# Two changes in a hybrid layer stack: the delta rule's block inverses and the linear attention's denominators

### What is the reference?

```python
# linear attention, 16 heads of 8, over all tokens
S = b[..., None, None] * S + pkt[..., :, None] * vt[..., None, :]
z = b[..., None] * z + pkt
num = jnp.einsum('bhd,bhde->bhe', pqt, S)
den = jnp.einsum('bhd,bhd->bh', pqt, z) + EPS
out = num / den[..., None]
...
# delta rule, 4 heads of 32, chunks of C = 64 tokens
A0 = -jnp.where(strict, jnp.einsum('bnid,bnjd->bnij', wk, wk) * L[:, None], 0.0)
A = jnp.linalg.inv(eye - A0)
intra = jnp.where(strict, jnp.einsum('bnid,bnjd->bnij', rk, wk) * L[:, None], 0.0)
def step(S, inp):
    v_corr = A_i @ v_i
    wk_corr = A_i @ wk_i
    v_new = v_corr - wk_corr @ S
    o_i = rkg_i @ S + intra_i @ v_new
    S = gamma_C * S + wkg_i @ v_new
return out + (alpha * o) @ Wr.T
```

### Which lines change?

In the linear attention the denominators are multiplied the other way round, `sq` as the stationary operand and 16 columns of `pick` as the moving one, so that 4 x 16 columns leave per round. They are inverted as such, spread by ScalarE over the 8 columns of each head, and turned back to rows by TensorE. ScalarE copies the numerators to SBUF. GpSimd takes the sum of the rotated queries and keys (`rotated`) for rounds 1 to 3.

In the delta rule each level keeps the inverse so far and the transposed factor side by side (`pair`, 96 columns a head). One product multiplies both by the level's factor, one more squares into the next factor, which VectorE masks and ScalarE copies. Two tiles go in turn in place of four, and the Gram matrices of the next pair are made along the way. The last chain covers two tiles. The outputs are produced transposed, and projection and residual move into the same stage; `dro` and 48 of 112 warming products go.

```diff
-                    nc.vector.tensor_scalar(den[:, :], den_y_ps[:, :], 1e-6, None, ALU.add).then_inc(S("den"), 1)
...
-                    nc.vector.reciprocal(rden[:, :], den[:, :]).then_inc(S("rden"), 1)
...
-                    tt(attn[:, :], num_ps[:, :], rden[:, :], ALU.mult).then_inc(S("attn"), 1)
+                    for i in range(TC):
+                        mm = nc.tensor.matmul(den_y_ps[:, i * HEADS:(i + 1) * HEADS], sq[:, n % SQS, i * P:(i + 1) * P],
+                                              pick[:, D, 0:P:D], start=True, stop=True)
...
+                    nc.vector.reciprocal(rden[:, :, :], den[:, :, :]).then_inc(S("rden"), 1)
...
+                    nc.scalar.activation(spread[:, :, :, :], rden[:, :, :].unsqueeze(3).to_broadcast([P, TC, HEADS, D]),
+                                         ACT.Copy).then_inc(S("spread"), 1)
...
+                        mm = nc.tensor.matmul(den_y_ps[:, i * P:(i + 1) * P], spread[:, i, :, :].rearrange("p h e -> p (h e)"),
+                                              G["ident"][:, :], start=True, stop=True)
...
+                    tt(attn[:, :], numer[:, :], den_y_ps[:, :], ALU.mult).then_inc(S("attn"), 1)
...
-                        if c + 1 < NC and e == 4:
-                            rotated(c + 1)
+                    pool.tensor_tensor(qk[:, :, :], rot[:, 0:4:2, :], rot[:, 1:4:2, :], ALU.add).then_inc(S("rotated"), 1)
...
-    GROUP = 4
-    WARM_FIRST, WARM = 64, 16
+    PAIR = 2
+    WARM_FIRST = 64
...
-                    mm = both(first[n], mt[n], A[n])
...
-                    if s < LEVELS - 1:
-                        both(first[n], AT[n], ma[n])
-                    mm = both(second[n], ma[n], AT[n])
...
+                    if s < LEVELS - 2:
+                        mm = both(pairs[n][:, :, 0:WIDE], now, two)
+                    elif s < LEVELS - 1:
+                        mm = both(pairs[n][:, :, 0:D], now, two[:, :, 0:D])
+                    else:
+                        pe.wait_ge(R("blocks"), t + 1)
+                        mm = both(squares[n], now, inverse_blocks[n])
+                    mm.then_inc(R("a"), 1)
+                    if s < LEVELS - 1:
+                        if s == 0 and g:
+                            pe.wait_ge(R("nwk"), t - PAIR + 1)
+                        both(squares[n], two[:, :, transposed], now).then_inc(R("b"), 1)
...
+                        nc.scalar.activation(pair[n][(s + 1) % 2][:, :, :], pairs[n][:, :, 0:WIDE], ACT.Copy).then_inc(R("pair"), 1)
...
-                tt(ma[n][:, :, :], first[n], halves[:, s, :].unsqueeze(1).to_broadcast([P, H, HALF]), ALU.mult).then_inc(R("ma"), 1)
...
-                        tt(A[n][:, :, :], A[n][:, :, :], first[n], ALU.subtract).then_inc(R("A"), 1)
-                    tt(AT[n][:, :, :], AT[n][:, :, :], second[n], ALU.subtract).then_inc(R("AT"), 1)
+                        tt(factor[n][:, :, :], squares[n], signed[:, s, :].unsqueeze(1).to_broadcast([P, H, HALF]),
+                           ALU.mult).then_inc(R("factor"), 1)
...
-                    tt(added[:, :], ds[c % 2][:, 0:P], blk[:, :], ALU.mult).then_inc(R("added"), 1)
+                    for h in range(H):
+                        mm = nc.tensor.matmul(ds[head(h), head(h)], wkg[rows(q), t, head(h)], vn[t % 2][rows(q), head(h)], start=True, stop=True)
...
+                    nc.tensor.matmul(z, ot[t % 2][:, :], wr[:, :], start=True, stop=True).then_inc(R("z"), 1)
```

More of the change, by code:

```diff
@@ L583, in _ @@
                         states(c, e)
-                        if c and e == 1:
+                        if c and e == 0:
+                            denominators(c - 1)
+                        if c and e == 2:
                             quotients(c - 1)
@@ L632, in _ @@
                             to_stream(c - 2)
+                        if c + 1 < NC and e == 3:
+                            rotated(c + 1)
                     if c:
@@ L1929, in _ @@
                     decayed(NC - 1)
[L1931 to L1977, removed]
@@ L1980, in state_chain @@
-def state_chain(nc, G, rkT, vwk, wkg, rkg, upper, nlower, nupper, halves, eye, hmask, blk, gC, out):
+        state_chain(nc, G, rkT, vwk, wkg, rkg, upper, nlower, signed, blocks, eye, eye_quarter, hmask, gC, alpha, wr)
+def state_chain(nc, G, rkT, vwk, wkg, rkg, upper, nlower, signed, blocks, eye, eye_quarter, hmask, gC, alpha, wr):
     H, D, LEVELS = 4, 32, 6
     HALF = P // 2
-    GROUP = 4
-    WARM_FIRST, WARM = 64, 16
-    GROUPS, SLOTS = NT // GROUP, 2 * GROUP
-    ident, identb = G["ident"], G["identb"]
-    with Stage(nc, "drr") as R:
[L1993 to L1996, removed]
+    PAIR = 2
+    WARM_FIRST = 64
+    GROUPS, SLOTS, INTRA = NT // PAIR, 2 * PAIR, 3 * PAIR
+    WIDE = D + HALF
+    X, U, ident, identb = G["X"], G["U"], G["ident"], G["identb"]
+    with Stage(nc, "drr") as R:
+        square = lambda name, count: [R.sb(f"{name}{n}", [P, H, HALF]) for n in range(count)]
+        first_factor = square("first_factor", SLOTS)
+        factor, inverse_blocks, inverse = (square(name, PAIR) for name in ("factor", "inverse_blocks", "inverse"))
+        first_pair = [R.sb(f"first_pair{n}", [P, H, WIDE]) for n in range(SLOTS)]
+        pair = [[R.sb(f"pair{n}_{k}", [P, H, WIDE]) for k in range(2)] for n in range(PAIR)]
+        intra = square("intra", INTRA)
@@ L2007, in state_chain @@
-        rows = lambda q: slice(HALF * q, HALF * (q + 1))
-        count = lambda g, s, n: ((LEVELS - 1) * g + s - 1) * GROUP + n + 1
-        count_A = lambda g, s, n: ((LEVELS - 2) * g + s - 1) * GROUP + n + 1
-        along = lambda g, s: [2 * GROUP * (g - 1) + 2 * (s - 1) + n for n in range(2)] if g and s < LEVELS - 1 else []
+        ot = [R.sb(f"ot{n}", [P, P]) for n in range(2)]
+        xu = R.sb("xu", [P, NT, P])
+        state = R.sb("state", [P, P])
+        wkm = [R.sb(f"wkm{n}", [P, H, P + 1]) for n in range(2)]
@@ new lines, in state_chain @@
+        pairs = [x[:, :].rearrange("p (h j) -> p h j", h=H) for x in wide]
+        ws, ds = step[:, 0:P], step[:, P:2 * P]
+        rows = lambda q: slice(HALF * q, HALF * (q + 1))
+        head = lambda h: slice(D * h, D * (h + 1))
+        transposed = slice(D, WIDE)
+        count_a = lambda g, s, n: (LEVELS * g + s) * PAIR + n + 1
+        count_b = lambda g, s, n: ((LEVELS - 1) * g + s) * PAIR + n + 1
+        count_pair = lambda g, s, n: ((LEVELS - 2) * g + s) * PAIR + n + 1
+        BEGIN = {(0, 1): 0, (1, 1): 1, (2, 1): 2, (3, 1): 3}
@@ new lines, in _ @@
+                heads_apart(1)
+                identity = eye_quarter[:, :].unsqueeze(1).to_broadcast([P, H, D])
+                for n in range(SLOTS):
+                    pool.tensor_tensor(first_pair[n][:, :, 0:D], identity, identity, ALU.mult).then_inc(R("identity"), 1)
+                for t in range(NT):
+                    k = t % SLOTS
+                    pool.wait_ge(R("nx"), t + 1)
+                    pool.tensor_tensor(first_factor[k][:, :, :], one, first_factor[k][:, :, :], ALU.add).then_inc(R("first_factor"), 1)
+                    pool.wait_ge(R("nt"), t + 1)
+                    pool.tensor_tensor(first_pair[k][:, :, transposed], one, first_pair[k][:, :, transposed], ALU.add).then_inc(R("first_pair"), 1)
+                    if t + 2 < NT:
+                        heads_apart(t + 2)
+                    if t % 2:
+                        pool.tensor_tensor(xu[:, t - 1:t + 1, :], X[:, t - 1:t + 1, :], U[:, t - 1:t + 1, :], ALU.add).then_inc(R("xu"), 1)
@@ new lines, in last @@
+                def last(g):
+                    for n in range(PAIR):
+                        t = PAIR * g + n
+                        pe.wait_ge(R("inverse"), t + 1)
+                        both(squares[n], inverse[n], vwk[:, t, :, :, :].rearrange("p h a d -> p h (a d)")).then_inc(R("vwk"), 1)
+                    for n in range(PAIR):
+                        t = PAIR * g + n
+                        pe.wait_ge(R("cv"), t + 1)
+                        nc.tensor.transpose(turned[n], cv[t % SLOTS][:, 1, :, :].rearrange("p h d -> p (h d)"), ident[:, :]).then_inc(R("turned"), 1)
@@ L2099, in chain_end, with end @@
+                    if q == 0 and t:
+                        pe.wait_ge(R("out"), t)
+                    for h in range(H):
+                        nc.tensor.matmul(outs[head(h), q, 0:HALF], state[head(h), head(h)], rkg[head(h), t, rows(q)], start=True, stop=False)
+                def end(c):
                     t, q = c // 2, c % 2
                     pe.wait_ge(R("vn"), c + 1)
-                    nc.tensor.matmul(ds[q][:, 0:P], wkg[rows(q), t, :], vn[t % 2][rows(q), :], start=True, stop=True).then_inc(R("ds"), 1)
@@ L2133, in _, with within @@
-                for c in range(2 * (NT - GROUP), 2 * NT):
-                    chain_start(c)
-                    chain_end(c)
+                        mm = nc.tensor.matmul(ds[head(h), head(h)], wkg[rows(q), t, head(h)], vn[t % 2][rows(q), head(h)], start=True, stop=True)
+                    mm.then_inc(R("ds"), 1)
```

(95 more changed lines are left out.)

264 lines of the change are left out of this document (122 added, 142 removed).

### What did one profiled run look like?

The page is one execution under the profiler, slowest core; times in us unless marked ns, Lnnn a source line. Parts: engine busy times, 40 slices in busy tenths (PEclk is TensorE's granted clock), DMA queues, the critical chain, the costliest instruction groups (busy, mean ns, idle before and its releaser), DMA issues. The chain is left out here.

```text
span 1398.3 us, 30269 instructions; the slowest of 8 cores (1375.1 to 1398.3 us)
## 1 busy us (share of the span) xinstructions
PE 1224.3 (88%) x12630; PEld 704.8 (50%) x12630; DVE 983.1 (70%) x1741; ACT 622.3 (45%) x1186; POOL 374.2 (27%) x351
## 2 busy tenths in 40 slices
PE   4997477999997975999999999996699779999996
PEld 2333266998886643433333333334477333555555
DVE  5999556776765466888999888804783875677754
ACT  3011242000002353567888888883575015555433
POOL 2456417202101143221211111101000561244442
PEclk9777587999996875889999999997699889999998
DMA  6000000000001414111000000003300391000000
GB/s 171 0 0 0 18 0 1 4 4 3 4 3 33 53 26 78 37 24 25 2 2 2 2 2 2 1 2 98 88 1 2 82 202 52 20 1 1 1 2 4
DMA packets 23832, 36.88 MB, mean 26 GB/s; under 512 B 6832, under 2 KB 19248, under 8 KB 22160
## 3 DMA queue, kind: packets, MB, share of 16 engines
q1 hardware_dynamic: 22256, 32.97, 10.6%
q0 software_dynamic: 1440, 1.98, 0.9%
HBM read 17.82 MB, written 0.13 MB: 13 GB/s over the span
## 5 line engine op out<-in xcount | busy, mean ns | idle before, releaser
L1691 DVE TENSOR_REDUCE caq_most<-caq_s 128x2 f32<-128x1024 f32 (+3 forms) x320 | 321.6, 1060 | 45.6 <-PE caq_s L1518 26.7
L1607 ACT ACTIVATE caq_pt<-caq_s 128x512 f32<-128x512 f32 (+3 forms) x640 | 299.1, 535 | 79.0 <-PE caq_s L1545 57.7
L1560 PE MATMUL caq_pv<-caq_pt,ca_vh 128*9 128x256 f32 (+2 forms) x2176 | 173.9, 392 | 0.6 <-ACT caq_pt L1607 0.5
L1537 PE MATMUL caq_s<-ca_qs,ca_ks 64*128 64x512 bf16 (+3 forms) x640 | 139.7, 360 | 13.5 <-ACT caq_pt L1607 7.7
L1512 PE MATMUL caq_s<-ca_ks,ca_qs 64*128 64x512 bf16 (+3 forms) x640 | 122.6, 371 | 8.9 <-PEq L40 4.9
L2675 POOL TENSOR_TENSOR ahead_room<-ahead_room 128x512 f32<-128x512 f32 x56 | 77.6, 1385 | 122.8 <-ACT ahead_room L2654 122.8
L2683 DVE TENSOR_REDUCE bas_most<-bas_s 128x2 f32<-128x1024 f32 x64 | 78.3, 1224 | 44.5 <-PE bas_s L2516 44.5
L1668 POOL TENSOR_TENSOR caq_rden<-caq_sums,caq_minus 128x16 f32<-128x16 f32 x16 | 46.5, 2905 | 221.8 <-ACT caq_sums L1628 221.8
L2654 ACT ACTIVATE ahead_room<-bas_s 128x1024 f32<-128x1024 f32 x64 | 65.6, 1024 | 89.0 <-PE bas_s L2534 89.0
L1512 PEld LDWEIGHTS caq_s<-ca_ks,ca_qs 64*128 64x128 bf16 x640 | 32.7, 95 | 109.5 <-DVE caq_most L1691 56.3
L1537 PEld LDWEIGHTS caq_s<-ca_qs,ca_ks 64*128 64x128 bf16 x640 | 49.5, 95 | 66.3 <-ACT caq_pt L1607 54.1
(11 more groups left out here) (418 smaller groups left out, 2432.4 us busy)
## 6 DMA issues: line engine op xcount, KB each, us to landing
ba_kT<-ahead_v SPq DMA_DIRECT2D x16, 256.0 KB, 5.0
ba_kT<-ahead_room SPq DMA_DIRECT2D x16, 256.0 KB, 5.1
ca_qs<-ca_parts SPq DMA_DIRECT2D x42, 64.0 KB
ahead_v<-in_ba_cos SPq DMA_DIRECT2D x4, 512.0 KB, 14.6
ahead_v<-in_ba_sin SPq DMA_DIRECT2D x4, 512.0 KB, 14.7
ca_ks<-ca_parts POOLq DMA_DIRECT2D x24, 64.0 KB, 5.1
ca_ks<-ca_parts SPq DMA_DIRECT2D x24, 64.0 KB
bak_w<-in_ba_w SPq DMA_DIRECT2D x8, 192.0 KB, 4.2
```

The lines of the kernel that those rows point to most:

```text
L1537: mm = nc.tensor.matmul(s2[job % RING][:, lo:CH], ks[half(h), 2 * q + a, k * P:(k + 1) * P], qs[half(h), 2 * q + a, c * CH + lo:(c + 1) * ...
L1560: mm = nc.tensor.matmul(pv[h * VW:h * VW + USED, lo:hi], vh[:, k, HEADS * q + h, :], pt[n % SLOTS][:, h, lo:hi], start=k == 0 and lo == 0, ...
L1607: nc.scalar.activation(pt[n % SLOTS][:, 2 * a + h, lo:CH], s2[job % RING][:, lo:CH], ACT.Exp, scale=scale).then_inc(S("emptied"), 1)
L1691: nc.vector.tensor_reduce(most[b % 2][:, 2 * a:2 * a + 2, i, k:k + 1], s1[u % UNITS][:, :, 0:T_.width(u)], AX.X, ALU.max).then_inc(S("max" ...
```

### How fast was the old version?

| | |
|---|---|
| time, median of 3 runs | 1420.89 us (1401.44 to 1459.22) |
| profiled execution: time, span | 1400.1 us, 1398.3 us |
| cores, span | 1375.1 to 1398.3 us |
| PE busy | 1224.3 us (88%) |
| DVE busy | 983.1 us (70%) |
| ACT busy | 622.3 us (45%) |
| POOL busy | 374.2 us (27%) |

### Did it help?

Run time went down by 3.1%.

| | before | after |
|---|---|---|
| time, median of 6 runs | 1407.66 us (1399.75 to 1459.22) | 1371.72 us (1355.03 to 1420.67) |
| profiled execution: time, span | 1400.1 us, 1398.3 us | 1362.4 us, 1360.5 us |
| PE busy | 1224.3 us | 1193.8 us (88%) |
| DVE busy | 983.1 us | 906.5 us (67%) |
| ACT busy | 622.3 us | 664.8 us (49%) |

The ratio after to before is 0.969, with a 95% interval of 0.9635 to 0.9744: of 1,400 us, 36 to 51 us are gone. The highest times in both columns come from executions in which one die ran at a lower clock; the ratio leaves them out.

The account below looks back on a forecast made before the run. VectorE was taken to bound the linear attention (10 us gain), TensorE the delta rule's levels (21 us); tail 10, projection 8, minus 10 for waits, about 29 there. Sum 39 us of 1420.9: 1382 us, range 1345 to 1410 us.

Parts of the forecast that it names:

- The levels: Delta rule's levels: bound by TensorE, 39 of 40 us busy; 12 products a tile instead of 15, 21 us in all.
- The 10 us of waits: Delta rule: 10 us subtracted for waits at each pair's end, with only two tiles in turn.
- The 21 us: Delta rule's levels: 2 x 16 instructions x 42 ns = 1.3 us saved a tile, 21 us in all.
- The set-off of 5 us: Delta rule: narrower Gram work and fewer warming products give some 5 us, which more, smaller chain products take back.
- the feared fall to half clock: Rival, delta rule's levels: TensorE waits, clock falls to 0.50, adding 50 us, 1432 us; chance of over 2% slower 0.07.
- VectorE's lighter work: Delta rule's levels: VectorE's 14 operations of 0.42 us a tile become 6, off the path.
- The tail: Delta rule's serial tail at half clock: over 20 us for eight chunks, four left, gain 10 us.
- The projection: Behind the delta rule: the projection's own stage goes, gain 8 us.
- The linear attention: Linear attention: bound by VectorE, 38.0 of 40 us busy; about 4.5 us a round in three rounds, counted as 10 us.
- GpSimd having room: Linear attention: GpSimd, 24.4 of 40 us busy, can take the sum of 1.20 us from VectorE.

### Why was the prediction right, and which steps of it missed?

The forecast was 1382 us, from a gain of 39 us: 29 in the delta rule and 10 in the linear attention. Measured was 1371.72 us, ratio 0.969, and 38 us between the two profiled spans. The forecast started from 1420.9 us, the median of three executions, where six gave 1407.66 us; that is why the time came out 10 us lower than said with nearly the same gain. The gain as a total held by luck, as two errors in it cancelled: the delta rule gave 35.8 us and the linear attention 2.5 us.

**The main cause is the delta rule's stage.** With its change alone the kernel took 1368.88 us (ratio 0.9714), and the stage fell from 212 to 177 us. It has three sources, all in the trace: the serial tail 15.5 us, the levels 13.1 us, the projection in the same stage 7.2 us.

**The levels: the mechanism held, its terms were both too large.** It was said that TensorE's throughput binds them, that fewer products with four wide ones are worth 21 us in all, and that 10 us of waits at the pairs' ends come off again, so that some 11 us remain; 13.1 were measured.

The 10 us of waits did not come: TensorE stood idle for 4.2 of 168.5 us, and for 4.6 of 181.8 us before. The 21 us were too many as well. The sum took 42 ns for each of a product's 16 instructions, the mean over all work of the stretch, where start to start in the timeline gives 0.56 us a product, 35 ns each; it took a third more for 96 columns, where 0.71 us is a quarter more; and it rounded 13.3 products to 13. With the times of the timeline (0.49 us for the one product of 32 columns), 15 products are 8.4 us a tile and the 12 new ones 7.3 us, an estimated 18 us in all. Some 5 us of it went elsewhere, and where was not tested. The set-off of 5 us for the Gram and warming products against dearer chain products was not tested either, and the rows speak against it: the Gram products were busy for 10.4 us before and 10.8 us after, the chain's four groups for 70 us before and 39 us after, tail included.

When each 96-column product was split into 32 and 64 columns, 0.27 us of TensorE time a product, the levels grew by 17.3 us = 64 x 0.27, which is the whole local cost, so TensorE does bind them. TensorE stayed at full clock with two tiles in turn (39.4 of 40 us busy), so the feared fall to half clock did not come. VectorE's lighter work (29 to 19 us in 40) was taken to be off the path; that fits the split product, where TensorE's whole cost came through, and was not tried by itself.

**The tail: mechanism right, size low, 10 us forecast and 15.5 measured.** The term halved "over 20 us for eight chunks". In the kernel before with its last four chunks left out, the tail went from 21.6 to 9.5 us. Its first chunks ran at full clock and took 2.06 and 2.34 us, the later one, at half clock, 2.75 us. A tail of half the length loses the dear half. The rest, 3.4 us, was not in the sum at all: the chunk itself got shorter. One chunk before, core 5, full clock (the timeline):

```profile
412.75 0.43 PE L2095 MATMUL drr_ws<-drr_state,drr_nwk 128*64 128x128 f32 x2
...
413.22 0.28 DVE L2188 TENSOR_TENSOR drr_vn<-drr_ws,drr_cv 64x128 f32<-64x128 f32 x1 [2.61 <-PE drr_ws L2095]
413.56 0.49 PE L2101 MATMUL drr_ds<-drr_vn,dr_wkg 64*128 64x128 f32 x2 [0.16 <-DVE drr_vn L2188]
...
414.08 0.29 DVE L2193 TENSOR_TENSOR drr_added<-drr_ds,dw_blk 128x128 f32<-128x128 f32 x1 [0.58 <-PE drr_ds L2101]
414.41 0.35 DVE L2197 SCALAR_TENSOR_TENSOR drr_state<-drr_state,dr_gC,drr_added 128x128 f32<-128x128 f32 x1
414.81 0.43 PE L2095 MATMUL drr_ws<-drr_state,drr_nwk 128*64 128x128 f32 x2 [0.19 <-DVE drr_state L2197]
```

And after, core 3:

```profile
396.82 0.43 PE L2133 MATMUL drr_step<-drr_state,drr_nwk 128*64 128x128 f32 x2 [0.47 <-DVE drr_state L2270]
...
397.30 0.29 DVE L2264 TENSOR_TENSOR drr_vn<-drr_step,drr_cv 64x128 f32<-64x128 f32 x1 [0.52 <-PE drr_step L2133]
397.64 0.23 PE L2143 MATMUL drr_step<-drr_vn,dr_wkg 64*32 64x32 f32 x4
...
397.98 0.35 DVE L2270 SCALAR_TENSOR_TENSOR drr_state<-drr_state,dr_gC,drr_step 128x128 f32<-128x128 f32 x1 [0.39 <-PE drr_step L2143]
398.38 0.43 PE L2133 MATMUL drr_step<-drr_state,drr_nwk 128*64 128x128 f32 x2 [0.36 <-DVE drr_state L2270]
```

The per-head 32-column products write only the diagonal blocks. The masking sum (`drr_added`, 0.33 us start to start) goes, and from `drr_vn` to the next operation on VectorE it is 0.68 us instead of 0.86. A chunk is 1.56 us instead of 2.06.

**The projection: held**, 8 us forecast and 7.2 measured (9.4 us behind the last state update before, 2.2 after).

**The linear attention: the step that failed.** It held that VectorE, 38.0 of 40 us busy, bounds the stage, so that what it sheds comes off the time (10 us), with GpSimd having room at 24.4 of 40 us. VectorE shed 11.2 us of reciprocals, 1.8 us of epsilon and 3.6 us of sums, and the stage gained 2.5 us. Most of what was shed came back as waits: in the medians of the cores, VectorE waited 7.6 us before and 18.4 us after for TensorE's products ahead of `la_kv` and `la_den`, and 2.8 us for the turned inverses. The scans took 1.4 us more.

Nor was "busy" free of waiting before. A scan takes 1.25 to 2.4 us in both kernels, a query product of GpSimd 1.26 to 2.3 us: they take turns. The changed kernel's timeline:

```profile
106.24 1.28 POOL L654 TENSOR_TENSOR la_sq<-la_st,la_phi 128x512 f32<-128x512 f32 x1 [1.16 <-DVE la_st L573]
...
107.26 1.33 DVE L573 TENSOR_TENSOR_SCAN la_st<-la_beta,la_st,la_kv 128x512 f32<-128x512 f32 x1
...
108.52 1.19 DVE L548 SCALAR_TENSOR_TENSOR la_phi<-la_qk,la_ex 128x1024 f32<-128x1024 f32 x1
108.67 2.16 POOL L654 TENSOR_TENSOR la_sq<-la_st,la_phi 128x512 f32<-128x512 f32 x1 [1.16 <-DVE la_st L573]
109.64 2.28 DVE L573 TENSOR_TENSOR_SCAN la_st<-la_beta,la_st,la_kv 128x512 f32<-128x512 f32 x1
```

The product that starts at 108.67 us meets `la_phi` and lasts 2.16 us in place of 1.27; the scan behind it meets the product and lasts 2.28.

What such turns cost is an estimate from rows: 36 scans and 36 products at 1.27 us each, 91.4 us, plus three `la_phi` at 1.2, four of GpSimd's sums behind the normalisation at 1.26, and the three moved sums at 2.35 us on GpSimd (1.2 on VectorE before) make 107 us after and 104 us before. From the first scan to the last product's end the median core took 109.7 us after and 111.3 us before. One scan and one product in turn are 2.43 us start to start in the timeline above, not 2.54, so both sums may be 4 us too high. By this estimate a lighter VectorE could give 8 to 12 us at most, and not 16.6, and moving the sum to an engine where it takes twice as long took 3 of them back. It does not explain by itself why only 1.6 us came.

The reciprocal had also given GpSimd a quiet stretch. In two of the four rounds its two sums behind the normalisation ran beside it or just behind it, and now they meet a scan. The first of them, core 3 before and after:

```profile
L620 POOL TENSOR_TENSOR la_hs<-la_hr,la_scale x4: 1256/1262/1271, 92.3 to 155.0; 128x512 f32<-128x512 f32 x4
...
L671 POOL TENSOR_TENSOR la_hs<-la_hr,la_scale x4: 1260/1722/2188, 93.3 to 154.5; 128x512 f32<-128x512 f32 x4
```

The Trainium skill, "SBUF — State Buffer", section "Who interferes with whom", says that a VectorE instruction with two SBUF inputs contends with a GpSimd instruction that reads SBUF, and that one with at most one SBUF input, outside the two-port modes, does not. By that rule the traces agree: the scans and the query products stretch, the latter also on meeting `la_phi`, while `la_kv` and the reciprocal, with one SBUF input each, keep 673 and 3353 ns.

The runs bear it out in part. With six of eight numerator products cut to 64 columns, TensorE being relieved, the stage ended at 158.7 us against 158.3, as the scans grew from 1535 to 1725 ns. With GpSimd's query products cut in the same way in three of four rounds it ended at 153.1 us; it was the only single cut that shortened the stage. So GpSimd's products are on the path, where the forecast had seen room. But only 1.7 us of that came off the scans, and 5.5 us off VectorE's waits for TensorE's products, so that the turns alone are the cause is not shown. With both cuts it ended at 154.0 us, so a further limit lies right behind, which stays open. With the moved sum put back on VectorE it ended at 158.3 us: the 3.4 us that the turns should have given back went into VectorE's 3.6 us more of work, if the estimate is right; that was not tried apart.

### What carries over to other kernels?

Before crediting a saving on a busy engine, look at the spread of its operations' durations: where two engines' operations stretch to nearly double when they meet, the sum of their undisturbed durations is close to a floor for the stage, and work without such a partner, like the reciprocal here, may be worth less than its length. A serial chain behind the last batch paid twice here, as nothing hid it and TensorE's clock was halved for most of it; smaller batches that shorten it can be worth more than the cheaper arithmetic they come with (15.5 against 13.1 us). Test for slack by making the suspected operation dearer: if the stage grows by the whole local cost, the engine has no slack there. A forecast whose total comes true is worth checking stage by stage.

### What did the hardware show that was not expected?

- 16 instructions on 64x64 tiles take 0.56 us at 64 columns and 0.71 us at 96; 32 and 64 columns one after the other take 0.98 us. Half as many columns again cost a quarter more time.
- In the serial tail of the kernel before with four chunks left out, the granted clock was 1.00 (2.4 GHz) for the first 4 us, with TensorE shown busy 3.5 of them, and 0.50 (1.2 GHz) behind, with 5.5 of 6 us. One chunk grew from 2.06 to 2.75 us by it.
- Relieving TensorE in the linear attention took 7 us off VectorE's waits ahead of `la_kv` and put 4.5 us on its 24 main scans and 1.9 us on the first eight (1652 to 1882 ns each): the time changed its name, and not its length. With the linear attention unchanged, single cores showed the same exchange (main scans 41.3 us, waits 3.4 us).
